# A graph network in nine passes: some engines may begin a step before the others have ended the last

## The edit

The one step semaphore becomes a pair, one for even and one for odd steps, so that an engine can wait for the step before the last. ScalarE and VectorE of the first node pass, GpSimd and VectorE of the second, do a part of step t after that weaker wait and the rest after the full one; GpSimd in the edge passes (not in L2's) keeps only the weaker wait, with index copies and scatters lagging one step more. VectorE in both node passes, and GpSimd in the second, get a `drain` ahead of the early part. The work of the steps is reordered to fit; the second normed output of the first pass lags by one step more, which makes that pass one step longer.

```diff
-def await_step(eng, due, step_done):
-    eng.wait_ge(step_done, due + ALL)
+def await_step(eng, due, u, step_done):
+    eng.wait_ge(step_done[(u - 1) % 2], due + (2 - u % 2) * ALL)
+def await_step_but_one(eng, due, u, step_done):
+    if not (isinstance(due, int) and due == 0):
+        eng.wait_ge(step_done[u % 2], due + u % 2 * ALL)
...
# GpSimd, edge passes (pool_program)
-                await_step(pool, t * ALL, step_done)
+                if ahead:
+                    await_step_but_one(pool, t * ALL, u, step_done)
+                else:
+                    await_step(pool, t * ALL, u, step_done)
...
# first node pass, ScalarE
-                        await_step(act, t, step_done)
+                        await_step_but_one(act, t, u, step_done)
+                        act.sem_inc(act_waited, 1)
+                        if on(8):
+                            for k in range(EARLY):          # EARLY = 3
+                                norm_tile(x2[(u - 8) % 4], y1[(u - 8) % 4], k, 1, u - 2)
+                        await_step(act, t, u, step_done)
...
-                        if on(7):
-                            for k in range(W):
-                                norm_tile(x2[(u - 7) % 4], y1[(u - 7) % 4], k, 1, u)
+                        if on(8):
+                            for k in range(EARLY, W):
+                                norm_tile(x2[(u - 8) % 4], y1[(u - 8) % 4], k, 1, u - 2)
...
# first node pass, VectorE
-                        await_step(dve, t, step_done)
+                        dve.drain()
+                        await_step_but_one(dve, t, u, step_done)
                         if on(2):   # three tiles of x1, then gap2, drain, var
...
                         dve.scalar_tensor_tensor(n_var[:], n_spread[:], 1.0 / D, n_gap2[:], ALU.mult,
                                                  ALU.add).then_inc(var_ready, ALL)
+                        await_step(dve, t, u, step_done)
...
# second node pass, GpSimd
-                        await_step(pool, due, step_done)
+                        pool.drain()
+                        await_step_but_one(pool, due, u, step_done)
                         pool.sem_inc(pool_checked, 1)
                         if on(8):
                             pool.tensor_tensor(x3b[(u - 8) % 4], x3[(u - 8) % 4], wide["beta"][:], ALU.add)
+                        await_step(pool, due, u, step_done)
+                        pool.sem_inc(pool_checked, 1)
...
# second node pass, VectorE: order after
+                        dve.drain()
+                        await_step_but_one(dve, t, u, step_done)
                         # gap2; shifts; two tiles of scaled_n (now two buffers)
+                        dve.drain()
+                        # var, then_inc(var_ready, ALL)
+                        await_step(dve, t, u, step_done)
                         # y2 (prompt_read); y4 (x3_read); stat(y5); wait root_ready; reciprocal
+                        dve.drain()
+                        # product; stat(y2); stat(y4); drain; the rest as before
```

More of the change, by code:

```diff
@@ L647, in pool_program @@
         def pool_program(pool, step_done, name, groups, gathers, scatter, steps, first_full, end_full, norms=0,
-                         add_index=None, scatter_tiles=range(K), plain=None):
+                         add_index=None, scatter_tiles=range(K), plain=None, ahead=True):
             indexed = sem(f"{name}_index_copied")
@@ L716, in body @@
                     pool.wait_ge(powered, t + 1)
-                pool.sem_inc(step_done, 1)
-            for t in (-2, -1, 0):
+                pool.sem_inc(step_done[u % 2], 2)
+            for t in (-2, -1, 0, 1):
                 copy_first_indexes(t, t)
             if plain:
-                pool.tensor_copy(put_now[0][:], first_put).then_inc(indexed, 1)
-                first_copies[0] += 1
+                for t in range(2):
+                    pool.tensor_copy(put_now[t][:], first_put(t)).then_inc(indexed, 1)
+                    first_copies[0] += 1
             if first_copies[0]:
@@ L749, in copy_next_indexes @@
         def copy_next_indexes(act, t, u, groups, gathered_by=(), put=None, put_lag=0):
-            if not isinstance(t, int) or t + 3 < groups:
+            if not isinstance(t, int) or t + 4 < groups:
                 for n, index in enumerate(gathered_by):
-                    act.activation(index_now[(u + 1) % 4][:, n * K:(n + 1) * K], index[:, bass.ds((t + 3) * K, K)], ACT.Copy)
-            if put is not None and (not isinstance(t, int) or 0 <= t + 1 - put_lag < groups):
-                act.activation(put_now[(u + 1) % 4][:], put(t + 1 - put_lag), ACT.Copy)
+                    act.activation(index_now[(u + 2) % 4][:, n * K:(n + 1) * K], index[:, bass.ds((t + 4) * K, K)],
+                                   ACT.Copy)
+            if put is not None and (not isinstance(t, int) or 0 <= t + 2 - put_lag < groups):
+                act.activation(put_now[(u + 2) % 4][:], put(t + 2 - put_lag), ACT.Copy)
         def put_at_last(b):
@@ L812, in pass_nodes_a @@
                                                 "factor", "early_shift"))
-            n_mean2, n_rstd, shifts = ([sb(f"na_{n}{i}", [P, C]) for i in range(2)]
-                                       for n in ("mean2_", "rstd_", "shift_"))
+            n_mean2 = [sb(f"na_mean2_{i}", [P, C]) for i in range(2)]
+            n_rstd, shifts = ([sb(f"na_{n}{i}", [P, C]) for i in range(4)] for n in ("rstd_", "shift_"))
             spare_cleared = sem("spare_rows_cleared")
@@ L817, in pass_nodes_a @@
             gathered = Tally(pair("na_gathered"), K)
-            LAST = 8
+            LAST = 9
+            EARLY = 3
             STEPS = WIDE_GROUPS + LAST
@@ L883, in _, with norm_tile @@
                 def _(act):
-                    act.sem_inc(step_done, 1)
-                    def norm_tile(to, of, k, at, u):
+                    act.sem_inc(step_done[1], 2)
+                    def norm_tile(to, of, k, at, made):
                         c = at * W + k
                         return act.activation(tiles_of(to)[k], tiles_of(of)[k], ACT.Identity,
-                                              bias=shifts[(u - 1) % 2][:, c:c + 1],
-                                              scale=n_rstd[(u - 1) % 2][:, c:c + 1])
+                                              bias=shifts[made % 4][:, c:c + 1],
+                                              scale=n_rstd[made % 4][:, c:c + 1])
                     def body(t, u, on):
-                        await_step(act, t, step_done)
+                        await_step_but_one(act, t, u, step_done)
[4 more added lines that the diff above has]
+                        await_step(act, t, u, step_done)
                         if on(2):
                             for k in range(ON_ACT):
-                                last = norm_tile(x1[(u - 2) % 4], x[(u - 2) % 4], k, 0, u)
+                                last = norm_tile(x1[(u - 2) % 4], x[(u - 2) % 4], k, 0, u - 1)
                             last.then_inc(x_read_act, ALL)
@@ L964, in body @@
                         dve.drain()
-                        dve.scalar_tensor_tensor(n_rstd[u % 2][:], n_factor[:], 1.5, n_inverse[:], ALU.add, ALU.mult)
-                        dve.scalar_tensor_tensor(shifts[u % 2][:], n_factor[:], 1.5, early[:], ALU.add,
-                                                 ALU.mult).then_inc(step_done, 1)
+                        dve.scalar_tensor_tensor(n_rstd[u % 4][:], n_factor[:], 1.5, n_inverse[:], ALU.add, ALU.mult)
+                        dve.scalar_tensor_tensor(shifts[u % 4][:], n_factor[:], 1.5, early[:], ALU.add,
+                                                 ALU.mult).then_inc(step_done[u % 2], 2)
+                    for i in range(4):
+                        dve.memset(shifts[i][:], 0.0)
+                        dve.memset(n_rstd[i][:], 1.0)
                     for i in range(2):
-                        dve.memset(shifts[i][:], 0.0)
                         dve.memset(n_mean2[i][:], 0.0)
-                        dve.memset(n_rstd[i][:], 1.0)
                     dve.memset(n_gap[:], 0.0)
@@ L981, in _ @@
                 def _(pe):
-                    pe.sem_inc(step_done, 1)
+                    pe.sem_inc(step_done[1], 2)
                     def body(t, u, on):
-                        await_step(pe, t, step_done)
+                        await_step(pe, t, u, step_done)
                         if on(3):
@@ L999, in body @@
                                                        row["xl_bias_lin"])
-                            last.then_inc(step_done, 1)
+                            last.then_inc(step_done[u % 2], 2)
                         else:
@@ L1015, in pass_nodes_b @@
             readt, act1, x3t, h3 = (new(2) for _ in range(4))
-            n4, scaled_n, dst_rows = (new(1)[0] for _ in range(3))
+            n4, dst_rows = (new(1)[0] for _ in range(2))
+            scaled_n = new(2)
```

(40 more changed lines are left out.)

151 lines of the change are left out of this document (75 added, 76 removed).

## The program it belongs to

```python
x = _layernorm(x + _L0_gnn_ref(x, ...))   # segment_max over dst of x[dst], x[src] @ W.T
x = _layernorm(x + _L1_gnn_ref(x, ...))   # attention: x @ Wl, x @ Wr, softmax over dst, self loops
x = _layernorm(x + _L2_gnn_ref(x, ...))   # segment_sum of gated x[col]; x + mlp(readout)
x = _layernorm(x + _L3_gnn_ref(x, ...))   # edge mlp, mean over dst, node mlp, inner layer norm
```

## Baseline

| what | value |
|---|---|
| profiled execution: its time, its span | 4132.78 us, 4131.0 us |
| busy over the span: VectorE, TensorE, GpSimd, ScalarE | 78%, 75%, 68%, 65% |
| first node pass (about 30 to 740 us), 400 to 422 us: one step | 7.18 us (ScalarE's L888 at 403.09 and 410.27) |
| same pass, 420 to 520 us: ScalarE, VectorE busy, DMA share | 99.53%, 91.47%, 0.83 |
| second node pass (about 2340 to 3450 us), 2700 to 2712 us: one step | 5.93 us (VectorE's L1184 at 2703.75 and 2709.68) |
| same pass, 2620 to 2720 us: VectorE, GpSimd, TensorE, ScalarE busy | 92.45%, 88.44%, 86.80%, 85.17% |
| same pass, a drain of VectorE inside the step | 0.08 us (L1179 ends at 2707.60, L1216 begins at 2707.68) |
| L3 edge pass, 3850 to 3873 us: one step | 11.31 us (VectorE's L2079 at 3849.40 and 3860.71) |
| L0 edge pass, 820 to 920 us: VectorE busy, DMA share | 80.70%, 0.96 |
| attention sums, 1520 to 1620 us: VectorE busy, DMA share | 91.92%, 1.00 |

### Its profile

The page is one execution under the profiler, slowest core; times in us unless marked ns, Lnnn a source line. Parts: engine busy times, 40 slices in busy tenths (PEclk is TensorE's granted clock), DMA queues, the critical chain, the costliest instruction groups (busy, mean ns, idle before and its releaser), DMA issues. The chain is left out here.

```text
span 4131.0 us, 80332 instructions
## 1 busy us (share of the span) xinstructions
PE 3086.7 (75%) x17271; PEld 2135.1 (52%) x17271; DVE 3235.6 (78%) x13930; ACT 2695.4 (65%) x6828; POOL 2822.8 (68%) x3055
## 2 busy tenths in 40 slices
PE   2777777677488467677777688888888886798883
PEld 2777777444222134356666355555555554354442
DVE  5999999687544489866665599999989999598887
ACT  2999999766355335522222488888888887566664
POOL 3555555176677336757776488888888888567776
PEclk9999999899799789988888899999999998899997
DMA  4888888699698489755554455555656554555541
GB/s 142 295 293 292 293 291 295 205 314 306 202 288 274 143 266 318 248 125 108 111 111 67 125 198 199 198 194 198 200 189 200 196 195 142 170 159 152 148 139 42
DMA packets 577620, 829.26 MB, mean 201 GB/s; under 512 B 97371, under 2 KB 300425, under 8 KB 577494
## 3 DMA queue, kind: packets, MB, share of 16 engines
q1 hardware_dynamic: 499094, 716.87, 52.3%
q0 software_dynamic: 78400, 111.04, 11.6%
HBM read 445.33 MB, written 386.98 MB: 201 GB/s over the span
## 5 line engine op out<-in xcount | busy, mean ns | idle before, releaser
L580 PE MATMUL bank<-ident,arena 128*128 128x128 f32 (+1 forms) x4508 | 675.8, 293 | 723.0 <-DVE rstd L1228 155.4
L580 PEld LDWEIGHTS bank<-ident,arena 128*128 128x128 f32 (+1 forms) x4508 | 515.7, 146 | 1002.4 <-issue 189.9
L696 POOL DMA_INDIRECT state<-arena,put_now x343 | 380.9, 1111 | 345.9 <-DVE l1c_shift L1783 125.5
L888 ACT ACTIVATE arena<-arena,na_shift,na_rstd 128x128 f32<-128x128 f32 x1274 | 510.1, 480 | 22.5 <-POOLq L866 12.0
L675 POOL DMA_INDIRECT arena<-state,index_now x392 | 417.2, 1064 | 155.1 <-issue 104.2
L1179 DVE BATCH_NORM_STATS2 bank<-arena 128x6 f32<-128x128 f32 x2352 | 502.9, 283 | 0.0
L861 POOL DMA_INDIRECT arena<-in_x_dram,index_now x392 | 372.0, 949 | 174.7 <-issue 95.4
L705 POOL DMA_INDIRECT readout<-arena,add_now x196 | 316.4, 1614 | 122.8 <-DMA readout<-arena,add_now 77.7
L1152 ACT ACTIVATE arena<-arena,shift,rstd 128x128 f32<-128x128 f32 x784 | 321.4, 486 | 0.0
L927 DVE BATCH_NORM_STATS2 na_stats<-arena 128x6 f32<-128x128 f32 x1568 | 321.0, 278 | 0.0
L1068 POOL TENSOR_TENSOR arena<-arena,n_beta 128x512 f32<-128x512 f32 x196 | 249.8, 1275 | 86.9 <-DVE rstd L1228 72.9
(11 more groups left out here) (328 smaller groups left out, 8265.3 us busy)
## 6 DMA issues: line engine op xcount, KB each, us to landing
state<-arena SPq DMA_DIRECT2D x196, 512.0 KB
readout<-zeros SPq DMA_DIRECT2D x198, 256.0 KB, 2.4
arena<-in_x_dram SPq DMA_DIRECT2D x98, 512.0 KB, 5.0
arena<-readout SPq DMA_DIRECT2D x196, 256.0 KB
arena<-state SPq DMA_DIRECT2D x196, 256.0 KB
state<-arena SPq DMA_DIRECT2D x196, 256.0 KB, 3.1
out_dram<-arena SPq DMA_DIRECT2D x196, 256.0 KB, 3.0
arena<-goes_on SPq DMA_DIRECT2D x147, 256.0 KB, 4.1
```

Of the source, the lines that this page charges most:

```text
L580: last = pe.transpose(to[0:width, k * P:(k + 1) * P], of[:, k * width:(k + 1) * width], ident[:])
L696: pool.indirect_dma_start(out=to_table, out_offset=bass.IndirectOffsetOnAxis(ap=put_now[u % 4][:, k:k + 1], axis=0), in_=from_ring[(u - at ...
L888: return act.activation(tiles_of(to)[k], tiles_of(of)[k], ACT.Identity, bias=shifts[(u - 1) % 2][:, c:c + 1], scale=n_rstd[(u - 1) % 2][:, ...
```

## Measured

Change in run time: -0.57%.

The changed kernel took 4105.96 us (median of seven runs, 4098.28 to 4117.36), the kernel before 4128.85 us (seven runs): a ratio of 0.9943, 95% interval 0.9931 to 0.9956, so about 23 us less. The profiled execution of the changed kernel had a span of 4115.6 us, 15.4 us less than the profiled one of before (4131.0 us). The profiled one of the changed kernel was the slowest of its seven (4117.36 us), so these sums leave about 8 us of the 23 us unassigned.

The account below looks back on a forecast made before the run. Each pass is bound by its busiest engine, and the change pays only where the step barrier makes that engine stand still. First node pass, second node pass, edge passes: 4131 - 11 - 4 - 3 = 4113 us, between 4090 and 4134 us.

Parts of the forecast that it names:

- the step that failed: L3 edge pass: GpSimd already issues across the boundary every 1.30 us, so a step's lead gives nothing; all edge passes 3 us.
- DMA engines 0.96 and 1.00 busy: L0 and attention sums: their DMA engines are this busy; their gain is counted in the 3 us for all edge passes.
- forecast at 11 us less: First node pass: 14 us less over 98 steps, about 3 us given back by the additional step.
- The forecast step of 7.04 us: First node pass: three early tiles fill ScalarE's boundary gap, so the step shrinks by 0.14 us to 7.04 us.
- VectorE, which was to stay just below ScalarE: First node pass: VectorE may start at once, with a drain of 0.08 us, and stays just below ScalarE.
- The additional step, forecast at 3 us: First node pass: one more step gives back about 3 us of the 14 us won.
- forecast at 4 us less: Second node pass, bound by VectorE at 92% busy: 0.02 us less a step, 4 us over 196 steps.
- The boundary went from 0.26 us to 0.25 us: Second node pass: VectorE's boundary, 0.26 us from rstd to y2, would become 0.16 + 0.08 = 0.24 us.
- VectorE would no longer pay for a step in which GpSimd is late: Second node pass: without the barrier VectorE stops paying steps with GpSimd or a load late; within the 4 us.
- the drain behind the reciprocal replaces the one behind y2's statistics: Second node pass, VectorE: the drain moves from behind y2's statistics to behind the reciprocal, replacing it; no cost was given.
- The rival that was named for a slower kernel: Second node pass: unhidden drains and second wait cost VectorE 0.15 us a step, 29 us; kernel 4149 us; chance slower 0.12.

## Afterwards

### Why the prediction was right, and by other terms than it named

**The main cause.** The kernel became faster in two places and slower in a third. In the profiled executions the first node pass took 10.9 us less, the edge passes together 11.5 us less, and the second node pass 7.1 us more. In the first node pass the cause is that ScalarE no longer stands still at the step boundary: with the old code of that pass put back alone the kernel took 4127.53 us, about 17 us more than the changed kernel, 10.4 of them in this pass. In the edge passes the cause is GpSimd's lead of one step: with that lead taken back alone, and all else changed, the kernel took 4136.61 us beside 4133.95 us for the kernel before, about 27 us more than the changed kernel. From first to last shift the lead is worth 14.7 us in L3, 4.9 us in L0 and 3.8 us in the attention sums. Most of this pays for the longer lags that came with it, told below.

**The edge passes: the step that failed.** The prediction gave all edge passes 3 us. It argued that GpSimd already issues over the step boundary at its own pace in L3 (one gather every 1.30 us), so that a lead gives nothing. That holds for a steady step, which is 11.3 us before and after. It does not hold for the pass, which has two regimes. While only the four gathers run, the others need up to 9.5 us a step once the pipeline is full and GpSimd idles 3.6 us in it; once the four scatters join, GpSimd is the limit. With the lead it begins that stretch 8 us sooner than without it (111.0 us into the pass instead of 119.0), or, against the kernel before (110.8 us), with one more group's gathers done (72 against 68). The others then run at their own 9.5 us until they have used up that store of work: 18 such steps instead of 12, and 21 steps over 11 us instead of 28. At the end of the pass, where GpSimd only scatters, VectorE waited 2.9 to 3.0 us a step for it without the lead. With two of four scatters left out, GpSimd has room in every step, and the pass took 522.8 us with the lead and 521.8 us without it.

For L0 and the attention sums the prediction argued from DMA engines 0.96 and 1.00 busy. In their steady steps, of 5.7 and 5.4 us, nothing changed indeed; what the lead gave lies in late and last steps. There VectorE waited for GpSimd, 6.6 us in total in L0 without the lead and 2.2 us with it, and in the sums 4.4 us without it and at most 0.5 us with it. That is most of the 4.9 us and all of the 3.8 us. No run took load off GpSimd in these two passes, so that it is saturated there as in L3 is argued and not shown.

That the stretch in L3 is bound by the issuing engine is also what the Trainium skill teaches to look for (Perfetto Trace Analysis, "What 'DMA-bound' means"): an issuing engine's track solid with transfers is bound on descriptor generation, not on data. The trace agrees as to the solid track, with rows of 0.94 to 1.69 us and 0.30 us between them, at a DMA share of 0.51 to 0.55; what fills a row no run here shows.

**What the lead cost.** It needs the scatter one step later, and that comes back behind each pass, where everyone waits for the last scatters. Between L0 and the attention logits the longest wait of TensorE's weight load (us in total, times, longest), before and after:

```profile
PEld bank L580 <- POOLq L730: 23.6, 1, 23.6
```

```profile
PEld bank L588 <- POOLq L742: 28.7, 1, 28.7
```

From VectorE's last shift in L0 to its first scan in the next pass it is 18.4 us before and 23.3 us after; behind the attention sums 26.7 and 31.0 us, behind L3 10.3 and 15.0 us. These three give back 13.9 us. That is why L0 and the sums, 5 and 4 us shorter inside, show no change from start to start, and why the lags without the lead made the kernel no faster than before.

**The first node pass** was forecast at 11 us less and gave 10.9 us in the profile; put back alone, it ended 10.4 us later and the kernel took 17 us more. The mechanism was right: ScalarE, 99.5% busy, crossed the boundary in 0.62 us where its own pace is 0.48 us, and now takes 0.47 us. But two terms of the sum were off, and that they cancelled is luck. The forecast step of 7.04 us came out as 7.08 us on average. VectorE, which was to stay just below ScalarE, lost its slack: where it used to wait 0.32 us for ScalarE, the jump back of the loop was hidden; now that jump stands bare, 0.41 us instead of 0.09 us in every fourth step, that step takes 7.32 us, and ScalarE waits for it (0.62 us instead of 0.38 us from its third early tile to the next). Behind the loop, in straight code, the step is 6.95 us. The additional step, forecast at 3 us, took 2.5 us, but the emptying of the pipeline as a whole cost nothing: nine steps in 40.2 us where eight took 40.8 us.

**The second node pass** was forecast at 4 us less and came out 7.1 us longer. The boundary went from 0.26 us to 0.25 us, as the prediction reckoned. It also reckoned that VectorE would no longer pay for a step in which GpSimd is late, and that came true once, for 3.2 us. What failed is the sentence that the drain behind the reciprocal replaces the one behind y2's statistics: the reciprocal, which used to be followed by the next operation after 0.12 us, is now followed by it after 0.29 us. Both stretches that were rearranged came out 0.03 us longer: 2.42 us against 2.39 up to the first statistics, where the second wait stands (0.11 us from the variance to the next start with it, 0.08 us in the kernel without it), and 2.09 against 2.06 from the reciprocal to factor. The straight step is 6.00 us instead of 5.93 us, and with the loop 6.07 instead of 5.98 us. The rival that was named for a slower kernel, that the drains and the second wait would not be hidden, was the right mechanism: it gave them 0.15 us a step and 29 us in the pass, and the step grew by 0.09 us and the pass by 7.1 us. With the pass put back alone, it took 5.3 us less in the trace, which the times of whole kernels (4106.85 us; ratios 0.9934 and 0.9943) are too coarse to show. A barrier in front of the engine that is always the last to reach it cost VectorE here no more than a drain. With the new order and the full wait together the kernel took 4151.81 us, because y4 comes later and ScalarE with it: the early start repays what the order costs, and no more.

**The sum.** Forecast -11, -4 and -3 us, 18 us together; in the profiled executions -10.9, +7.1 and, for all edge passes, -11.5 us, 15.4 us together, and 23 us in the medians. That the total came out near the forecast is luck: an error of 9 us in the edge passes and one of 11 us in the second node pass have opposite signs.

### What to carry to other kernels

Before calling a lead worthless because an engine is saturated, look at where its saturated stretch begins and ends: a lead lets the saturated engine enter that stretch with more work done, and its price, a longer lag, falls due at the end of the pass. For the engine that reaches a barrier last, the barrier cost 0.14 us (ScalarE, 0.62 us instead of 0.48 us) to 0.17 us (VectorE, 0.26 us instead of 0.09 us); ScalarE could start early without a drain and won that, VectorE needed a drain that cost as much (0.25 us) and won nothing, so splitting its step pays only if the reordering adds no drain of its own. And when the slack at a barrier goes, what it was hiding (here the loop's jump) becomes part of the step.

### What the runs showed of the hardware

- In the first node pass, where VectorE's loop jumps back, it showed 0.3 us more once its slack was gone (a gap of 0.41 us against 0.09 us), in every fourth step.
- In the L3 pass most of GpSimd's indirect transfers took 0.94 to 1.11 us each, and one or two in each step 1.4 to 2.0 us; each was followed by 0.30 us, so that eight of them made 11.3 us and not 10.3 us. What stretches them was not tried.
- Small VectorE operations (records of 0.15 to 0.23 us) start 0.06 to 0.10 us apart when nothing separates them, and 0.24 to 0.30 us apart over a drain. The Trainium skill (VectorE: DVE Perf Modes, "The DRAIN you can't avoid") says that the next operation waits until the pipe is empty and that one which is not held starts earlier; the second half is what these rows show.
